# Attention with an FFN on one core: values kept turned, sums spread by transfers, output three batches behind

**Profiler page.** One profiled execution on the slowest core, in us unless ns is written; L12 is line 12 of the kernel. 1 busy time (PEld: TensorE's weight loads), 2 busy tenths in 40 slices (PEclk: granted clock), 3 DMA queues, 4 the chain that ended last, 5 costly groups with the idle time before them and its releaser, 6 DMA issues.

```text
span 475.9 us, 15147 instructions
## 1 busy us (share of the span) xinstructions
PE 424.3 (89%) x5006; PEld 175.7 (37%) x5006; DVE 405.0 (85%) x651; ACT 369.3 (78%) x814; POOL 314.4 (66%) x404
## 2 busy tenths in 40 slices
PE   2578988998999999999999899999999999999982
PEld 1243433433434343333433343434334344333331
DVE  5898999998898899888999889888989999999412
ACT  3787687888787878887878878887888888888870
POOL 5799594766677776766676667776677767633333
PEclk9985599999999999999999999999999999999996
DMA  7950513124141415141322414141415142320000
GB/s 207 269 176 2 156 56 115 57 68 134 60 135 54 127 33 155 45 150 49 113 86 68 132 55 133 45 131 35 155 45 155 47 128 76 90 59 13 13 12 22
DMA packets 69177, 43.60 MB, mean 92 GB/s; under 512 B 3731, under 2 KB 65686, under 8 KB 69142
## 3 DMA queue, kind: packets, MB, share of 16 engines
q1 hardware_dynamic: 68614, 42.88, 29.6%
q10 hardware_dynamic: 528, 0.26, 0.2%
HBM read 21.89 MB, written 17.30 MB: 82 GB/s over the span
## 4 chain that ended last, share of the span: by engine, by line
PE 55%; DVE 18%; ACT 11%; issue 9%; SPq 2%; DMA 2%; ACTq 1%; POOL 1%; DVEq 0%; POOLq 0%
PE ps_values L1078 17%; PE ps_cols L1047 16%; ACT probs L658 9%; DVE maxima L894 8%; PE ps_side L1103 5%; PE ps_side L1108 5%; PE ps_side L1148 4%; PE ps_side L1120 4%; PE ps_side L1142 2%; DVE inverse L904 2%; DVE largest L794 2%; PE ps_rows L1021 2%; DVE heads L910 2%; DMA xg<-in_L_attn_x 2%; DVE stats L760 1%
## 5 line engine op out<-in xcount | busy, mean ns | idle before, releaser
L894 DVE TENSOR_REDUCE maxima<-ps_rows 128x4 f16<-128x1024 f32 x256 | 308.6, 1227 | 26.0 <-PE ps_rows L1021 22.8
L658 ACT ACTIVATE probs<-ps_cols 128x512 f32<-128x512 f32 x512 | 278.3, 599 | 50.6 <-PE ps_cols L1047 48.2
L1078 PE MATMUL ps_values<-probs,v_pad 128*32 128x256 f32 x2048 | 163.8, 392 | 4.3 <-ACT valuesT L705 1.3
L1047 PE MATMUL ps_cols<-q_stack,k_stack 32*128 32x256 f16 x1024 | 135.7, 274 | 14.7 <-DVE maxima L894 5.0
L1021 PE MATMUL ps_rows<-k_stack,q_stack 32*128 32x256 f16 x1024 | 135.6, 281 | 1.7 <-DVE maxima L894 1.7
L565 POOL TENSOR_SCALAR x_magic<-x_magic 128x256 f32<-128x256 f32 x32 | 12.9, 404 | 104.4 <-DVE x_magic L943 55.4
L1047 PEld LDWEIGHTS ps_cols<-q_stack,k_stack 32*128 32x128 f16 x1024 | 41.6, 92 | 102.6 <-ACT probs L658 63.0
L1078 PEld LDWEIGHTS ps_values<-probs,v_pad 128*32 128x32 f32 x2048 | 41.2, 108 | 60.2 <-issue 59.4
L512 POOL TENSOR_TENSOR turned<-turned,table 128x512 f32<-128x512 f32 x32 | 40.8, 1274 | 6.2 <-ACT turned L676 5.8
L676 ACT ACTIVATE turned<-ps_side,bias_cols 128x256 f32<-128x256 f32 x64 | 30.2, 472 | 16.7 <-PE ps_side L1103 15.8
L1021 PEld LDWEIGHTS ps_rows<-k_stack,q_stack 32*128 32x128 f16 x1024 | 40.5, 93 | 5.9 <-issue 3.5
(11 more groups left out here) (104 smaller groups left out, 446.1 us busy)
## 6 DMA issues: line engine op xcount, KB each, us to landing
q_stack<-scratch_q SPq DMA_DIRECT2D x32, 256.0 KB, 3.3
k_stack<-scratch_k SPq DMA_DIRECT2D x32, 256.0 KB, 4.0
scratch_q<-parts SPq DMA_DIRECT2D x16, 256.0 KB, 2.5
scratch_k<-parts SPq DMA_DIRECT2D x16, 256.0 KB, 2.5
out<-result SPq DMA_DIRECT2D x32, 128.0 KB, 1.8
xc<-xnT SPq DMA_DIRECT2D x14, 256.0 KB, 2.4
scratch_q<-parts SPq DMA_DIRECT2D x16, 128.0 KB, 2.2
scratch_k<-parts SPq DMA_DIRECT2D x16, 128.0 KB, 2.2
```

The lines of the kernel that those rows point to most:

```text
L658: nc.scalar.activation(probs[:, h % 8, :], ps_cols[:, h % 2, :], ACT.Exp, scale=SCALE)\
L894: v.tensor_reduce(to, ps_rows[u % 2][:], AX.X, ALU.max, negate=True).then_inc(rows_reduced, 1)
L1047: ins = mm(ps_cols[:, j, kt * SEQ:(kt + 1) * SEQ], k_stack[rows, buf, t, kt * P:(kt + 1) * P], q_stack[rows, buf, t, :], start=True, stop= ...
L1078: ins = mm(ps_values[32 * j:32 * j + 32, g * SEQ:(g + 1) * SEQ], v_pad[:, buf, kt, h, :], probs[:, h % 8, kt * SEQ:(kt + 1) * SEQ], start= ...
```

**Old kernel.**

| what | number |
|---|---|
| time, median of 3 runs | 477.67 us (477.6 to 477.82) |
| the profiled execution's own time | 477.68 us |
| its span | 475.9 us |
| busy, whole span: PE, VectorE (DVE), ScalarE (ACT), GpSimd (POOL) | 424.3, 405.0, 369.3, 314.4 us |
| busy in the 100 us from 200 to 300: PE, DVE, ACT, POOL | 94.39, 89.75, 81.71, 69.42 us |
| maxima reductions by DVE from 100 to 400 us (8 to a batch) | 187, so about 12.8 us a batch |
| mean granted PE clock | 0.965 of full speed |
| chain of waits that ended last: PE, DVE, ACT, "issue" | 55%, 18%, 11%, 9% |
| issue of the two stores of k's parts at 255.75 and 256.38 us on SP's queue | 0.59 and 0.61 us |

**Task.**

```python
xn = _layernorm(x)                                  # over the 128 values
q, k = _rope(xn @ Wq.T + bq), _rope(xn @ Wk.T + bk)
v = xn @ Wv.T + bv                                  # 16 heads of 8 values
attn = softmax(q k^T / sqrt(8)) per head            # 256 x 256 per head and batch
vals = attn v, heads side by side                   # 256 x 128 per batch
a = vals @ Wo.T + bo
f = bf16((fp8(xn) @ fp8(weight).T) * scales + bias) # one scale for all of xn, one for weight
out = x + a + f
```

**Patch.** The values stay turned. ScalarE's copy of the value sums goes to one of two buffers; a transfer gathers the 16 x 256 sums, spread over 128 partitions, VectorE takes 32 reciprocals a partition, a transfer stores them in DRAM, another loads them broadcast to the 16 partitions of each head, and GpSimd multiplies. The side jobs `turn_values` and `turn_heads` are gone; `out` multiplies the two halves of the heads with a Wo that is padded to the layout of the value sums, so it has twice as many matmuls with Wo. `out` moves from two to three batches behind, the tables of jobs are rearranged, SP's order of transfers changes with them, and three instead of two batches run after the last round. Some set-up code for the padded Wo and bias (memsets, one more bias turn and matmul, two turns of Wo) is left out below, and so are the declarations.

```diff
-EVEN = {1: ("turn_heads", -2), 2: ("out", -2), 3: ("k0", 4), 4: ("turn_maxima", 1), 5: ("turn_values", -1),
-        6: ("k1", 4)}
-ODD = {0: ("v0", 1), 1: ("turn_heads", -2), 2: ("out", -2), 3: ("v1", 1), 4: ("turn_maxima", 1),
-       5: ("turn_values", -1), 6: ("q0", 5), 7: ("q1", 5)}
+EVEN = {0: ("q1", 4), 1: ("out", -3), 4: ("turn_maxima", 1), 5: ("k0", 4), 6: ("v0", 2), 7: ("k1", 4)}
+ODD = {0: ("v1", 1), 1: ("out", -3), 4: ("turn_maxima", 1), 7: ("q0", 5)}
...
-              (-1, 4): ("turn_maxima", 0), (-1, 5): ("v0", 0), (-1, 6): ("v1", 0), (0, 0): ("pair", 13),
-              (0, 1): ("pair", 14), (0, 2): ("q0", 4), (0, 3): ("q1", 4), (0, 5): ("k0", 4), (0, 7): ("pair", 15),
-              (1, 1): ("weight8", 0), (1, 2): ("largest_x", 0)}
+              (-1, 4): ("turn_maxima", 0), (-1, 5): ("v0", 0), (-1, 6): ("v1", 0), (-1, 7): ("q0", 4),
+              (0, 1): ("pair", 13), (0, 2): ("pair", 14), (0, 3): ("pair", 15), (1, 1): ("largest_x", 0),
+              (1, 3): ("weight8", 0)}
...
@@ -424,6 +429,40 @@
                     sp.dma_start(q_stack[3:P:32, buf, t, :], max_rows[4 * t:4 * t + 4, k % 2, :])\
                       .then_inc(shift_loaded[t][k % 2], 16)
 
+            def gather_sums(it, k):
+
+
+                if exists(it, k):
+                    sp.wait_ge(values_copied, batch(it, k) + 1)
+                    pass_wait(sp, sp_passed)
+                    if due(count := batch(it, k)):
+                        sp.wait_ge(sums_inverted, count)
+                        pass_wait(sp, sp_passed)
+                    sp.dma_start(sums[:], valuesT[HEAD:P:16, k % 2].rearrange("r (c w) -> r c w", w=32))\
+                      .then_inc(sums_gathered, 16)
+
+            def store_inverse(it, k):
+                if exists(it, k):
+                    sp.wait_ge(sums_inverted, batch(it, k) + 1)
+                    pass_wait(sp, sp_passed)
+                    if due(count := batch(it, k) * 16):
+                        sp.wait_ge(factor_loaded, count)
+                        pass_wait(sp, sp_passed)
+                    sp.dma_start(scratch_inverse.rearrange("r (c w) -> (r c) w", w=32), inverse[:])\
+                      .then_inc(inverse_stored, 16)
+
+            def load_factor(it, k):
+
+
+                if exists(it, k):
+                    sp.wait_ge(inverse_stored, (batch(it, k) + 1) * 16)
+                    pass_wait(sp, sp_passed)
+                    if due(count := batch(it, k)):
+                        sp.wait_ge(heads_ready, count)
+                        pass_wait(sp, sp_passed)
+                    src = scratch_inverse.rearrange("r (one w) -> r one w", one=1).to_broadcast([8, 16, 2 * SEQ])
+                    sp.dma_start(factor[:], src).then_inc(factor_loaded, 16)
+
             def store_result(it, k):
                 if exists(it, k):
                     sp.wait_ge(result_ready, batch(it, k) + 1)
@@ -442,27 +481,38 @@
                     store_parts(0, it, 6)
                     return
                 for k in range(0, UNROLL, 2):
+                    gather_sums(it, k - 2)
                     if not (isinstance(it, int) and batch(it, k) == 0):
                         load_xc(it, k + 4)
-                    store_parts(1, it, k + 2)
-                    if not (isinstance(it, int) and batch(it, k) == 0):
+                    if isinstance(it, int) and batch(it, k) == 0:
+                        store_parts(1, it, k + 2)
+                    else:
                         load_shift(it, k)
-                    store_result(it, k - 3)
+                        store_parts(1, it, k + 2)
+                    store_inverse(it, k - 2)
+                    store_result(it, k - 4)
+                    load_factor(it, k - 2)
                     load_stacks(it, k + 2)
                     load_stacks(it, k + 3)
-                    if isinstance(it, int) and batch(it, k) == 0:
-                        load_shift(it, k + 1)
-                        store_parts(0, it, k + 4)
-                    else:
-                        store_parts(0, it, k + 4)
-                        load_shift(it, k + 1)
-                    store_result(it, k - 2)
+                    gather_sums(it, k - 1)
+                    load_shift(it, k + 1)
+                    store_parts(0, it, k + 4)
+                    store_inverse(it, k - 1)
+                    store_result(it, k - 3)
+                    load_factor(it, k - 1)
...
+            gather_sums(ROUNDS, -2)
+            store_inverse(ROUNDS, -2)
+            store_result(ROUNDS, -4)
+            load_factor(ROUNDS, -2)
+            gather_sums(ROUNDS, -1)
+            store_inverse(ROUNDS, -1)
+            load_factor(ROUNDS, -1)
             for k in (-3, -2, -1):
                 store_result(ROUNDS, k)
...
-                    if due(count := side("out", it, k - 1)):
+                    if due(count := side("out", it, k - 2)):
                         pool.wait_ge(side_read, count)
                     bias = bo_rows[:].rearrange("p (one d) -> p one d", one=1).to_broadcast([P, 2, P])
                     rows = xg[:, bass.ds(batch(it, k) * 2, 2), :]
-                    g.tensor_tensor(x_bias[:], rows, bias, ALU.add).then_inc(x_bias_ready, 1)
+                    g.tensor_tensor(x_bias[:, k % 2], rows, bias, ALU.add).then_inc(x_bias_ready, 1)
...
+            def scale_heads(it, k):
+
+                if exists(it, k):
+                    pool.wait_ge(factor_loaded, (batch(it, k) + 1) * 16)
+                    pool.wait_ge(values_copied, batch(it, k) + 1)
+
+                    if due(count := side("out", it, k - 1)):
+                        pool.wait_ge(side_written, count)
+                    g.tensor_tensor(headsT[:], valuesT[:, k % 2], factor[:], ALU.mult).then_inc(heads_ready, 1)
...
-                    finish(it, k - 2)
+                    scale_heads(it, k - 2)
+                    finish(it, k - 3)
+                    quantise(it, k - 1)
                     add_bias(it, k - 1)
-                    quantise(it, k - 1)
 
             rounds(pool, body)
+            scale_heads(ROUNDS, -2)
+            finish(ROUNDS, -3)
             quantise(ROUNDS, -1)
+            add_bias(ROUNDS, -1)
             finish(ROUNDS, -2)
-            add_bias(ROUNDS, -1)
+            scale_heads(ROUNDS, -1)
             finish(ROUNDS, -1)
...
-                elif name == "turn_heads":
-
-                    if due(count := side("out", it, j - 1)):
-                        act.wait_ge(side_written, count)
-                    ins = nc.scalar.copy(headsT[:], ps_side[:, 0:SEQ])
...
@@ -700,9 +761,9 @@
                 if exists(it, k):
                     act.wait_ge(values_summed, batch(it, k) * QUADS + QUADS)
 
-                    if due(count := side("turn_values", it, k - 1)):
-                        act.wait_ge(side_written, count)
-                    nc.scalar.copy(valuesT[:], ps_values[:]).then_inc(values_copied, 1)
+                    if due(count := batch(it, k) - 1):
+                        act.wait_ge(heads_ready, count)
+                    nc.scalar.copy(valuesT[:, k % 2], ps_values[:]).then_inc(values_copied, 1)
...
                 for g in range(2):
-                    to = dst[:, 64 * g:64 * g + 64].rearrange("p (j e d) -> p j e d", e=2, j=4)
+                    to = dst[:, g, :].rearrange("p (j e c) -> p j e c", e=2, j=4)[:, :, :, 0:HEAD]
                     ins = v.tensor_copy(to, src[:, 64 * g:64 * g + 64].rearrange("p (e j d) -> p j e d", e=2, j=4))
...
                 dve.wait_ge(side_written, side(name, it, j))
-                if name == "turn_values":
-                    groups = ps_side[:].rearrange("p (h c) -> p h c", c=16)
-                    v.reciprocal(inverse[:], groups[:, :, 8]).then_inc(sums_inverted, 1)
-                    dve.wait_ge(sums_inverted, batch(it, j) + 1)
-
-                    if due(count := side("turn_heads", it, j - 1)):
-                        dve.wait_ge(side_written, count)
-                    factor = inverse[:].rearrange("p (h one) -> p h one", one=1).to_broadcast([P, 32, HEAD])
-                    ins = v.tensor_tensor(heads[:].rearrange("p (h d) -> p h d", d=HEAD), groups[:, :, 0:HEAD],
-                                          factor, ALU.mult)
-                elif name in ("largest_w", "largest_x"):
+                if name in ("largest_w", "largest_x"):
...
                     both = ps_side[:].rearrange("p (a t d) -> p a t d", a=2, t=2)
                     v.scalar_tensor_tensor(ffn[:], both[:, 1], unscale, bias, ALU.mult, ALU.add)
-                    ins = v.tensor_tensor(attn[:], both[:, 0], x_bias[:], ALU.add)
+                    ins = v.tensor_tensor(attn[:], both[:, 0], x_bias[:, j % 2], ALU.add)
                 ins.then_inc(side_read, 1)
+
+            def invert_sums(it, k):
+
+
+                if exists(it, k):
+                    dve.wait_ge(sums_gathered, (batch(it, k) + 1) * 16)
+                    if due(count := batch(it, k) * 16):
```

(112 more changed lines are left out.)

**Forecast.** PE was taken to set the pace, busy 94.4 us in 100. Per pair, 1.5 us of stall against 0.66 saved lost 0.85, 12 us over 14 pairs; 477.7 + 12 + 3 was rounded down to 490 us, range 470 to 507.

**Effect.** Slower: a run takes 12.1% more time than it did.

The changed kernel takes 535.26 us (534.14 to 537.42, 4 runs) against 477.75 us before (477.6 to 478.33): the ratio is 1.1207, with a 95% interval of 1.1165 to 1.1249, or 57.5 us more. The profiled execution of it has a span of 532.2 us and a mean granted clock of 0.889.

A forecast was written before the change was run, and what follows sets the result against it.

The forecast's parts named there:

- Slower, by the stacks in SyncE's queue: SP's in-order queue: k_stack load 3.8 us later against 0.7 us slack, up to 3 us PE stall every second batch; slower 0.66.
- Part of it covers waits that PE has anyway (5.6 us in 100), so I count half: PE's stall in every second batch: of up to 3 us, only 1.5 us was counted as lost.
- TensorE's saving, 0.33 us a batch or 9 us: PE, 28 steady batches: turns of values (0.60 us) and heads (0.37) go, matmuls with Wo add 0.64; 0.33 us less each.
- The end, 3 us more: End of the kernel: the values pass three transfers in a row instead of two turns, 3 us more or less.
- The strongest way to the other side: Steady part: maxima ready early, stacks in time, PE's 9 us count in full against 4 at the end: 472.5 us; faster 0.30.

**Why the prediction was right in its direction and wrong in its size.**

**The main cause.** SyncE's queue issues its transfers in order, and a wait in it holds up all that stands behind. Ahead of the loads of the q and k stacks, which had 0.7 us to spare by the prediction's reading, the change puts a round trip through DRAM (a store of the reciprocals, the wait for its landing, a load of the factor) and the two stores of k's parts, which had stood ahead of the shifts (the transfers of the row maxima). TensorE stalls in every second batch, 14 times 4.1 us or 57.8 us in all, and its granted clock falls to 0.50 at each stall. Without the three transfers, and with the stores of k's parts back ahead of the shifts, the changed kernel took 461.2 us; with the stores back alone it took 504.9 us (one run). So the round trip is the larger part, 43.7 us, and the place of the stores the other 30.3 us up to 535.3. A round trip of the same sizes, added ahead of the stacks of the kernel before, took that from 477.7 to 532.5 us.

**Slower, by the stacks in SyncE's queue: right.** The prediction said that the k_stack load would be issued 3.8 us later, measured from the shifts; it was 3.72 us (7.64 against 3.92). That this is so close is in part luck: the two stores took 1.43 us instead of 1.2, and the round trip added some 2.2 instead of 2.6, as the store of the output, issued before as well, now fell into the wait. It said "up to 3 us of PE stall in every second batch"; the one in the pair around 260 us is 3.63 us, the mean of 14 is 4.1. The k_stack load takes 4.8 us at the median instead of 4.0, which was not in the sum and makes up most of the 1.1 us by which the stall was longer than 3.

**"Part of it covers waits that PE has anyway (5.6 us in 100), so I count half": this step failed.** A stall of 3 us was set at 1.5. The reason does not carry it: 5.6 us in 100 are 1.4 us in a pair of batches, so the half would have needed every wait of the pair to fall into the stall, and the rest of the change takes most of these waits away (without the three transfers TensorE is busy 98.35 us in 100). The trace shows the whole stall: TensorE runs dry at 263.29 us and starts at 266.92, when the stack lands. In full, 14 stalls of 3 us would have been 42 us instead of the 21 counted, and the measured 57.8 us are 37 us over that term.

**The clock: left out.** The sum priced the stall as idle time alone. After that same stall the eight matmuls of a value sum took 1.01 us instead of 0.57. With three unused matmuls put into all stalls but the first, so that TensorE stays busy while it waits, the kernel took 521.4 us: 13.9 us are the clock's, and rather more, as it still fell at four of the 14 stalls. The Trainium skill, "TensorE: Matmul & The Clock Gate", section "HAM oscillation — how this bites in real kernels", describes a kernel whose waits for transfers let the clock fall again and again. The trace agrees: granted clock 1.00 ahead of the stall, 0.50 from 268 to 270 us.

**TensorE's saving, 0.33 us a batch or 9 us: too small, but on the right side.** From the copy of batch 1's value sums to that of batch 29's, the kernel before takes 357.6 us and the one without the three transfers 336.3, which is 0.76 us a batch or 21 us. Of this 0.3 to 0.5 us is work: 0.3 by an estimate from the busy shares (12.8 x 0.944 against 12.0 x 0.984, about 12.1 and 11.8 us a batch), 0.5 by the rows of the jobs, where the two turns of 0.97 us go and the matmuls of the output with Wo grow from 0.64 to 1.09 us, by less than the 0.64 counted. The rest is idle time that went. The division by VectorE between the two turns stood in the chain of waits before and is a likely source, but no run shows it by itself.

**The end, 3 us more: right.** From the last copy of the value sums to the end of the span it is 16.2 us instead of 13.4. The chain shows the three transfers in a row, with 1.85, 1.45 and 3.72 us.

These parts make the sum. From the 461.2 us without the transfers, 57.8 us of stalls and 13.9 us of slow clock lead to 532.9 us; 535.3 were measured. The rest of 2.4 us is not taken apart. Against the sum of the prediction, 492.7 us, the result is 42.6 us more: 21 for the half that was left out, 15.8 for stalls longer than 3 us, 13.9 for the clock, less 12 for the larger saving; some 4 us stay open.

**The strongest way to the other side: it did not come, and the runs show what it would have taken.** The stacks would have had to arrive in time. With the stacks issued ahead of the round trip the kernel took 511.0 us, with the stores of k's parts ahead of the shifts 504.9 (one run each), with both 484.3 to 494.4. With both no stack is late, but in the pair of batches around 240 us the reciprocals, issued behind the stacks, land 4.2 us after their issue; over the run GpSimd waits 41.4 us for the factor and VectorE 17.0 us for the sums, and TensorE 21.5 us for VectorE's maxima. So the order gives back 41 to 51 of the 57.5 us, and the round trip in the one queue is too long for a gain in either place tried. Issuing the three transfers from another engine was not tried. Nor was the removal of the transfers with the shifts still ahead of the stores, so it is open whether the place of the stores alone would cost anything without the round trip.

**What to carry to other kernels.**

Before a transfer that has to wait is added to a queue that issues in order, list what stands behind it and how much time each of those has to spare: here 0.7 us, against two stores and a round trip that put the load 3.7 us back, for a factor that TensorE waited for only once, at the end. When a stall of TensorE lies on the path, count it in full and add what the lower clock takes from the work behind it (here 57.8 and 13.9 us), unless a row shows waits that it covers. Work taken from the busiest engine is no gain if what takes its place makes that engine wait for more: the same jobs gave a kernel of 461 us without the transfers and with the stores in their old place, and one of 535 us with both.

**What the runs showed of the hardware.**

- A store of 16 KB from SBUF to DRAM took 1.94 us from issue to landing in the pair around 260 us of the changed kernel, and 4.2 us where it was issued right behind four stack loads of 256 KB. The Trainium skill, "DMA: Bandwidth & Descriptors", section "Two DMAs through the same engine are not ordered", says that the issuing engine has to wait for the first transfer's semaphore before it issues one that depends on it. No run here left that wait out. The traces show its price: the loads of the stacks, which do not depend on it, wait in the queue as well (k_stack issued at 262.50 us, behind the store of the reciprocals at 259.01 and the load of the factor at 261.10).
- A stall of 3.63 us was followed by TensorE at half its clock, and the value sums of eight matmuls took 1.01 instead of 0.57 us. With 2.84 us of unused matmuls ahead of a remaining wait of 1.07 us, the sums behind it ran at full speed (0.64 us for the eight in that view, as in the kernel before).
